# A gated cross-attention block with 4-bit weights: the last three weight chunks scaled in place, four chunk loads behind the last softmax sums, and sixteen table bends moved out of the attention

## The edit

Three things. `ATT_STEPS` moves 16 of the 112 bends from attention positions to feed-forward positions (80 and 20 of them lay there before, 64 and 36 lie there now; 12 come earlier). The loads of chunks 2 to 5 are all issued at position 48, behind that position's sums (2 and 3 were issued at position 47). Chunks 11, 12 and 13 are no longer stored and loaded: GpSimd writes the scaled chunk straight into its place of `wf_raw`, when the stage that last read that place is done. Some splits of chunks move by a position with this.

```diff
-ATT_STEPS = [2, 1, 2] * 16 + [1] * AHEAD + [2] * 7
+ATT_STEPS = [1, 1, 2] * 16 + [1] * 4 + [2] * 8 + [4] + [3] * 4
+
+DIRECT = MT - 3
...
-WF_LOAD = [max(DONE_AT[m] + 4, NCH // B + LAG + 1 if m < 2 else NCH - 1 if m < 4 else NCH if m < AHEAD else
-               NCH + LAST_OF[m - AHEAD] + 2) for m in range(MT)]
-WF_SPLIT = [at + 2 if m >= AHEAD else NCH + m - 2 if m >= 2 else NCH - 8 + 3 * m for m, at in enumerate(WF_LOAD)]
+
+WF_LOAD = [max(DONE_AT[m] + 4, NCH // B + LAG + 1 if m < 2 else NCH if m < AHEAD else NCH + LAST_OF[m - AHEAD] + 2)
+           for m in range(DIRECT)]
+WF_SPLIT = [at + (1 if at >= NCH + 2 * AHEAD else 2) if m >= AHEAD else NCH + m - 2 + (m == 2) if m >= 2 else NCH - 8 + 3 * m
+            for m, at in enumerate(WF_LOAD)]
+WF_SPLIT += [max(DONE_AT[m] + 1, WF_SPLIT[-1] + 1 + m - DIRECT) for m in range(DIRECT, MT)]
...
         def load_scales(on, i):
-            if i >= 2:
+            if i >= DIRECT + 2:
+                on.wait_ge(w_ready, i - 1)
+            elif i >= 2:
                 on.wait_ge(w_stored[i % 2], 16 * (i // 2))
...
                     if k == DONE_AT[i] + 2:
-                        store_chunk(sp, i)
+                        if i < DIRECT:
+                            store_chunk(sp, i)
                         if i + HELD < MT:
                             load_codes(sp, i + HELD)
-                    if k == DONE_AT[i] + 4 and i + 2 < MT:
+                    if k == DONE_AT[i] + (4 if i < DIRECT else 2) and i + 2 < MT:
                         load_scales(sp, i + 2)
...
             def round_wf(m):
-                act.wait_ge(wf_in[m], 16)
+                if m < DIRECT:
+                    act.wait_ge(wf_in[m], 16)
+                else:
+                    act.wait_ge(w_ready, m + 1)
                 act.copy(wf[:, m % AHEAD, 0, :], wf_raw[:, m % AHEAD, 1, :]).then_inc(wf_hi, 1)
...
-                        pool.tensor_tensor(scale_in[:, i % 2, :], code_in[:, i % HELD, :].bitcast(F32),
-                                           scale_in[:, i % 2, :], ALU.mult).then_inc(w_ready, 1)
+                        to = scale_in[:, i % 2, :]
+                        if i >= DIRECT:
+                            pool.wait_ge(y_done, LAST_OF[i - AHEAD] + 1)
+                            to = wf_raw[:, i % AHEAD, 1, :]
+                        pool.tensor_tensor(to, code_in[:, i % HELD, :].bitcast(F32), scale_in[:, i % 2, :], ALU.mult
+                                           ).then_inc(w_ready, 1)
```

More of the change, by code:

```diff
@@ L445, in _ @@
                         load_wo(sp, n)
-                for m in range(MT):
+                for m in range(DIRECT):
                     if k == WF_LOAD[m]:
```

## The computation

```python
# x (2, 256, 512), context (2, 512, 512); 16 heads, 4 key/value heads, head size 96
x = x + tanh(g_xattn) * xattn(layernorm(x), ctx, Wq, Wk, Wv, Wo)   # keys and values from [ctx, latents]
x = x + tanh(g_ffn) * ffn(layernorm(x), ...)
# ffn: M = 1792
w = NF4_CODE[q.reshape(-1)]                    # 16-entry table
w = w.reshape(-1, 64) * absmax[:, None]        # one scale per 64 weights
h = silu(x @ Wg.T) * (x @ Wu.T)
y = h @ Wd.T
```

## The kernel as it stood

| what | value |
|---|---|
| device time, median of 3 | 452.05 us |
| time of the profiled execution; its span | 452.04 us; 450.3 us |
| TensorE matmul, VectorE, ScalarE, GpSimd busy in the span | 421.6, 240.1, 284.7, 173.9 us |
| TensorE matmul busy, 100 to 200 and 200 to 300 us | 99.75 and 94.35 us |
| the same, 300 to 330, 340 to 350 | 25.12, 8.60 us |
| the same, 360 to 420 us | 60 us |
| mean granted clock, 300 to 330 us | 0.94 |
| GpSimd product with the scales | 14 times, mean 3576 ns |
| ScalarE idle before the Silu of a late stage (396 to 421 us) | 6.29 us each |

### One profiled run, no edit

How to read it: one execution, slowest core, us unless ns; L and a number is a source line. 1 busy time by engine, 2 the same in 40 slices (tenths; PEclk the granted TensorE clock), 3 DMA queues, 4 the chain that set the end, 5 groups by cost and what they waited for, 6 DMA issues and landing times.

```text
span 450.3 us, 5361 instructions
## 1 busy us (share of the span) xinstructions
PE 421.6 (94%) x2008; PEld 331.4 (74%) x2008; DVE 240.1 (53%) x393; ACT 284.7 (63%) x279; POOL 173.9 (39%) x118
## 2 busy tenths in 40 slices
PE   5999888989999999999898998899599899999997
PEld 5999687666777776777676775566488798888875
DVE  3987556536463473544577644721469534533334
ACT  4365969299975678858857848987553479422010
POOL 5022033054961853929637606929044030400000
PEclk9999999989999999999999999999899999999999
DMA  8960102765635757368735448454474247340002
GB/s 278 335 182 6 43 25 70 227 194 111 212 105 165 182 182 181 83 192 251 231 96 204 88 140 226 160 157 167 142 219 148 63 167 256 140 135 6 0 1 93
DMA packets 24906, 65.99 MB, mean 147 GB/s; under 512 B 9392, under 2 KB 9648, under 8 KB 24880
## 3 DMA queue, kind: packets, MB, share of 16 engines
q1 hardware_dynamic: 24880, 65.65, 47.6%
HBM read 53.48 MB, written 12.09 MB: 146 GB/s over the span
## 4 chain that ended last, share of the span: by engine, by line
PE 73%; DVE 10%; DMA 8%; ACT 5%; issue 2%; SPq 1%; DVEq 0%
PE bank L458 15%; PE bank L460 14%; PE bank L459 14%; PE bank L570 14%; PE bank L536 4%; PE bank L556 4%; PE bank L552 4%; DMA den<-oS 4%; PE bank L553 4%; ACT code_in L683 3%; DVE negmax L804 2%; DMA qT_hi<-negmax 2%; DMA wq_raw<-in_wq_t 1%; DVE hT_lo L885 1%; DVE wf L773 1%
## 5 line engine op out<-in xcount | busy, mean ns | idle before, releaser
L683 ACT ACTIVATE code_in<-code_in 128x1536 f32<-128x1536 f32 (+1 forms) x112 | 165.8, 1484 | 1.3
L916 POOL TENSOR_TENSOR scale_in<-code_in,scale_in 128x1536 f32<-128x1536 f32 x14 | 50.1, 3576 | 105.0 <-ACT code_in L683 105.0
L570 PE MATMUL bank<-prob,v 128*97 128x512 f32 x192 | 90.2, 593 | 0.0
L804 DVE TENSOR_REDUCE negmax<-bank 128x1 fp32r<-128x768 f32 x64 | 61.1, 955 | 40.3 <-PE bank L536 40.1
L707 ACT ACTIVATE prob<-bank 128x1024 f32<-128x1024 f32 x48 | 48.8, 1016 | 41.9 <-PE bank L556 41.7
L458 PE MATMUL bank<-xT_hi,wf 128*128 128x256 f32 (+1 forms) x160 | 52.6, 329 | 1.5 <-DVE wf L773 0.9
L536 PEld LDWEIGHTS bank<-kT_hi,qT_hi 96*128 96x128 f32 x128 | 36.8, 313 | 23.0 <-DVE negmax L804 13.4
L536 PE MATMUL bank<-kT_hi,qT_hi 96*128 96x512 f32 (+1 forms) x128 | 45.8, 439 | 7.6 <-DVE negmax L804 6.6
L460 PE MATMUL bank<-xT_hi,wf 128*128 128x256 f32 (+1 forms) x160 | 52.2, 326 | 0.0
L459 PE MATMUL bank<-xT_lo,wf 128*128 128x256 f32 (+1 forms) x160 | 52.0, 325 | 0.0
L570 PEld LDWEIGHTS bank<-prob,v 128*97 128x97 f32 x192 | 29.9, 164 | 28.0 <-issue 26.6
(11 more groups left out here) (102 smaller groups left out, 855.1 us busy)
## 6 DMA issues: line engine op xcount, KB each, us to landing
code_in<-in_codes SPq DMA_DIRECT2D x14, 768.0 KB, 6.6
scale_in<-in_absmax SPq DMA_DIRECT2D x28, 384.0 KB, 5.8
ffn_weights<-scale_in SPq DMA_DIRECT2D x14, 768.0 KB, 4.5
wf_raw<-ffn_weights SPq DMA_DIRECT2D x14, 768.0 KB, 4.9
wq_raw<-in_wq_t SPq DMA_DIRECT2D x24, 256.0 KB, 6.0
wo_raw<-in_wo_t SPq DMA_DIRECT2D x7, 768.0 KB, 7.4
rB<-softmax_sums SPq DMA_DIRECT2D x16, 192.0 KB, 3.4
ctx_raw<-in_ctx_t SPq DMA_DIRECT2D x8, 256.0 KB, 7.0
```

The source lines that it names most:

```text
L570: mm = pe.matmul(bank[0:HD + 1, 6, :], v[b][:, t, g, :], prob[:, k % RING, a, :], start=t == 0, stop=t == KT - 1)
L683: act.activation(src.bitcast(F32), src if j == 0 else src.bitcast(F32), ACT.Prelu, bias=bias, scale=scale, alpha=alpha).then_inc(bent, 1)
L804: dve.tensor_reduce(negmax[:, n % 2, t:t + 1], bank[:, 4:6, :].rearrange("p a n -> p (a n)")[:, 0:KEYS], AX.X, ALU.max, negate=True).then_ ...
L916: pool.tensor_tensor(scale_in[:, i % 2, :], code_in[:, i % HELD, :].bitcast(F32), scale_in[:, i % 2, :], ALU.mult).then_inc(w_ready, 1)
```

## Timing with the edit

New time over old: 1.0121, so slower.

The changed kernel takes 457.9 us (median of 6 runs, 457.61 to 459.96) against 452.31 us for the kernel before, timed beside it: ratio 1.0121, 95% interval 1.0082 to 1.0159, so it is slower by about 5.6 us. The profiled execution has a span of 456.0 us against 450.3, with a mean granted clock of 0.976 against 0.991.

What follows compares the result with a forecast made beforehand. The prediction took TensorE to bound the kernel from the first feed-forward stage on. Its terms, 452.05 - 1.5 + 1 - 0.9 + 0.5, gave 451.2 us, leaned down to 450.5, range 446.5 to 455.

Steps and rivals of the forecast that it cites:

- Chunk 2 is there at 322 to 324 us, its first matmul starts at 325.5 to 327 against 325.6 before, a loss of 1 us: Start of feed-forward: chunk 2, issued near 317 instead of 309.4 us, arrives later than the former 319.47; 1 us lost.
- the unfavourable case: At chunks 2 and 3: four queued loads bring them some 4 us later, TensorE restarts at half clock; 456 us.
- TensorE waits about as long: Early feed-forward: the 4.9 us wait for hT_lo goes, and TensorE waits about as long one place later, at chunk 2.
- Part of the 4.9 us may stay won: At the hT_lo wait: some of its 4.9 us may remain gained, a reason to lean from 451.2 to 450.5 us.
- Four loads in flight: Strongest way to a loss: four queued loads bring chunks 2 and 3 some 4 us later than expected; 456 us.
- The attention, 1.5 us gained: Attention: sixteen bends fewer on ScalarE relieve TensorE's waits there, 1.8 us for ScalarE and 2.7 for maxima; 1.5 us gained.
- the wait for ScalarE that I had named: Attention: TensorE waited only 1.8 us for ScalarE, one of the waits behind the 1.5 us gain counted there.
- Chunks 11 to 13 scaled in place, 0.9 us gained and 0.5 lost: Feed-forward: three stores, three loads and the late 0.9 us wf wait go; two more GpSimd products cost 0.5 us.
- The 0.5 us for two more products: Feed-forward: charge for two more 3.6 us GpSimd products, since one had already stretched a VectorE remainder to 3.6 us.

## Review

### Why the prediction was wrong

I forecast 450.5 us (446.5 to 455) and leaned to faster. The kernel takes 457.9 us, 1.2% more than before.

**The main cause.** The loads of weight chunks 2 and 3 were issued behind the whole round trip of the last softmax sums, and behind a pair of scale loads. While SyncE waited for that round trip, the DMA engines were 15% busy, in the same 8 us in which they had moved 378 GB/s before. Chunk 2 arrived at 326.3 us instead of about 319.5, and TensorE waited 11.4 us for its remainder, where it had waited 4.9 us for the hidden activations of stage 1 (`hT_lo`). With those two loads and the split of chunk 2 put back to their old places, and everything else of the change kept, the kernel took 449.94 us, 0.9917 of the kernel before; with only their move made in the kernel before it took 458.29 us, 1.0107 of it. Both directions name the same part. Within it, the scales in front cost 3.3 us of chunk 2's arrival (with them behind the chunks it came at 323.0 us); with the scales behind and the later legs of the trip not waited for either, it came at 317.1 us.

**"Chunk 2 is there at 322 to 324 us, its first matmul starts at 325.5 to 327 against 325.6 before, a loss of 1 us": this step failed, by its size.** The issue was forecast right (317.20 for 317), and so were rounding and remainder (3.3 us for 3.25). The arrival was not: 326.3 us, and the first matmul began at 329.6, 4.0 us later than before. The 5 to 7 us allowed from issue to arrival are what such a load takes with nothing large in front: 6.4 us with the scales behind it, and as much with the loads put back (310.51 to 316.86 us), both times close behind a transfer of 192 KB. Behind the pair of scale loads it took 9.1 us. Those loads move slowly: where they ran alone, the engines moved 207 GB/s at 98% busy, against 415 GB/s with chunk loads. The forecast named them for the issue time and allowed little or nothing for their transfer.

**A term was missing: the half clock.** The forecast compared only the starts of chunk 2's first matmul (measured 4.0 us apart). But in the kernel before that matmul came at the end of a stretch at half clock, with 0.5 us of it left; after the change it came at the beginning of one that lasted to 334.9 us, 5.3 us. The 4.8 us more at half speed cost about 2.4 us (an estimate, half of them), and 4.0 + 2.4 is close to the 6.3 us by which the Silu of stage 3 starts later. Such a stretch followed every one of these waits: about 3.3 us of half clock in TensorE's work after waits of 2.2, 3.7 and 4.9 us, and 3.9 to 5.3 us after waits of 8.1, 8.8 and 11.4 us. So even the forecast arrival would not have given the forecast time: with the scales behind the chunks, chunk 2 arrived at 323.0 us and its first matmul began at 326.9, both as forecast, and the time was still 1.0034 of before. I named a restart at half clock only in the unfavourable case, and it belonged into the sum. The Trainium skill, "TensorE: Matmul & The Clock Gate", part 1, gives N / 1.2 GHz from start to start for matmuls on a cold array; an estimate from it is 213 ns for 256 columns. The trace of the changed kernel agrees, with 0.21 us between starts (334.06, 334.27, 334.49).

**"TensorE waits about as long": this did not follow from the forecast itself.** TensorE had run out of other work at 318.2 us, so a first matmul at 325.5 to 327 already meant a wait of 7.3 to 8.8 us, not of 4.9. The 1.5 us gained in the attention may be counted twice as well: a start in absolute time already holds what the attention gives.

**"Part of the 4.9 us may stay won": not so as placed.** The sums did land 3.3 us after their issue instead of 10.2, and the wait for `hT_lo` vanished, as forecast. But the weights were wanted just as early. I judged the sums and the weights one after the other; they compete for one queue, and taking one out of the other's way shifted the wait and lengthened it. With the loads issued directly behind the first 2 KB of sums, so that both are early, the wait for chunk 2 was 2.2 us and the time 0.9966 of before; what then suffers is the next leg of the sums, 7.9 us for 2 KB. The Trainium skill, "DMA: Bandwidth & Descriptors", rules for kernel authors, says to issue a DMA early, compute, and wait late; here the waits for the round trip stood in front of the issues, and 6.6 us passed from the sums' issue to the first chunk's.

**Four loads in flight: not the reason.** I had named them as the strongest way to a loss, with chunks 2 and 3 some 4 us later and 456 us. The size came near, but by luck: the delay had another cause. With chunks 4 and 5 held back until chunk 3 had landed, chunk 2 arrived at 326.2 us and the wait stayed 11.4 us (458.04 us, 1.0104 of before).

**The attention, 1.5 us gained: right in size.** The first feed-forward Silu starts 1.2 us earlier. But the wait for ScalarE that I had named did not shrink (1.8 us before, 1.9 after); what vanished were 2.7 us of waits for rows of maxima by DMA, while the waits for the maximum itself grew from 3.1 to 3.9 us. Whether the fewer bends or the moved transfers did this was not tried.

**Chunks 11 to 13 scaled in place, 0.9 us gained and 0.5 lost.** The last stage gives back 1.2 us (from +6.3 to +5.1), and the 0.9 us wait is gone; whether the scaling in place or the splits moved with it did this was not tried. The 0.5 us for two more products did not appear before the last Silu: the difference is 6.3 us at stage 3 and at stage 18, though the four bends of one position made one Silu 0.9 us late in between. A product did stretch work of VectorE, as feared (a chunk's remainder took 5.1 us beside one, where 1.75 us is usual), but TensorE did not wait for it. After the last Silu 0.6 us were lost, for a reason left open. The gains of the change are therefore real, and came out with the loads put back: 3.6 us at the last Silu, of which about 1.2 us is a shorter wait for `hT_lo` than before.

### What to carry to other kernels

A queue that waits is as costly as a queue that is full. Before a load is put behind a small urgent transfer, ask what that transfer waits for in the same instruction stream: being behind its first 2 KB cost next to nothing here (chunk 2 arrived at 317.1 us, against 316.9 ahead of it), being behind its whole round trip left the DMA engines nearly idle for 6.6 us while TensorE used up the work that should have hidden the load. Look also at what else the new position lets in front (here a pair of scale loads worth 3.3 us), count their bytes at the rate at which such loads really move, and count the half clock behind a wait for the work that then meets it.

### What the runs showed of the hardware

- The scale loads (two of 384 KB, each one row spread over 64 partitions) ran at 207 GB/s with the DMA engines 98% busy where they were alone in the queue, half of the 415 GB/s of the plain chunk loads ahead of them. Bytes alone undercount what such a load puts in front of the next.
- Loads of 768 KB queued behind others did not slow the ones ahead: with four in flight ScalarE's roundings of chunks 2 and 3 began at 326.31 and 328.19 us, and with the last two held back at 326.16 and 327.99.
- A 2 KB transfer issued right behind two such loads took 7.5 us to land, one issued 3.7 us after the first of four took 7.9 us, one just ahead of four 4.1 us, and one with none near it 1.4 us.
- TensorE's work ran at half clock for 3.3 us and more after each of the waits of 2.2 to 11.4 us at chunk 2 or just before it.
